# A decoder layer on 8 cores: the decay-weighted keys read out of PSUM by ScalarE instead of VectorE

### What is the reference?

```python
def step(S, inp):
    qt, kt, vt, bt, gt = inp
    S = S * jnp.exp(gt)[..., None, None]
    for i in range(nh):                                   # nh = 3
        ki, vi, bi = (kt[:, :, i], vt[:, :, i], bt[:, :, i])
        kS = jnp.einsum('bhd,bhde->bhe', ki, S)
        S = S + bi[..., None, None] * (ki[..., None] * (vi - kS)[:, :, None, :])
    o = jnp.einsum('bhd,bhde->bhe', qt, S)
    return (S, o)
```

### Which lines change?

`weighted_keys` goes from VectorE's program to ScalarE's. One product over 96 x 512 elements, with `kend` broadcast along the row, becomes four activations over 96 x 128 elements with `kend` as their scale per partition. The semaphore `ks_v` becomes `ks_a`, and ScalarE waits besides for `norm_v`, which says that `kend` is written. In ScalarE's steady step the first half stands behind `outer_weights` and ahead of `root_sums`, the second behind the last `outer_block` and ahead of `stage_v` and `first_turned`; on VectorE they stood behind `refined_turned` and behind `n_and_weights(q, 1)`.

```diff
@@ ScalarE @@
+                    def weighted_keys(g):
+                        act.wait_ge(s["norm_v"], 4 * itn + 4)
+                        act.wait_ge(s["kt_ps"], 2 * itn + g + 1)
+                        if state:
+                            act.wait_ge(s["su_ps"], 2 * ((CH - 1) * b + c) + g + 1)
+                        for j in range(G):
+                            h = G * g + j
+                            ins = A(Ks[:, h, :], bank[1][0:L, P * j:P * j + P], ACT.Copy, scale=kend[n % SLOTS][:, h:h + 1])
+                        ins.then_inc(s["ks_a"], 1)
...
                         power(3)
+                        weighted_keys(0)
                         outer_block(0, 2, 3, "r02_ps", "rf_a")
                         blocks(q)
                         stage_v(m)
                         first_turned(q)
+                        weighted_keys(1)
                         return
...
                     if back:
                         outer_weights()
+                        weighted_keys(0)
                     if state:
                         root_sums()
...
                     if back:
                         outer_block(0, 2, 3, "r02_ps", "rf_a")
+                        weighted_keys(1)
                     if back and front:
                         stage_v(m)
...
@@ TensorE (also in start, scores) @@
                     def outer(g):
                         pe.wait_ge(s["y_a"], 2 * it + g + 1)
-                        pe.wait_ge(s["ks_v"], 2 * it + g + 1)
+                        pe.wait_ge(s["ks_a"], 2 * it + g + 1)
...
                     def keys(g):
                         if g == 1:
-                            pe.wait_ge(s["ks_v"], 2 * itn + 1)
+                            pe.wait_ge(s["ks_a"], 2 * itn + 1)
                         elif state:
-                            pe.wait_ge(s["ks_v"], 2 * itn)
+                            pe.wait_ge(s["ks_a"], 2 * itn)
...
@@ VectorE @@
-                    def weighted_keys(g):
-                        hs = slice(G * g, G * g + G)
-                        v.wait_ge(s["kt_ps"], 2 * itn + g + 1)
-                        if state:
-                            v.wait_ge(s["su_ps"], 2 * ((CH - 1) * b + c) + g + 1)
-                        v.tensor_tensor(Ks[:, hs, :], bank[1][0:L, :].rearrange("r (h d) -> r h d", d=P),
-                                        kend[n % SLOTS][:, hs].unsqueeze(2).to_broadcast([L, G, P]), ALU.mult).then_inc(s["ks_v"], 1)
...
                         sums(3)
-                        weighted_keys(0)
                         wn(0, 1)
                         sums(4)
                         turned(q)
                         inverse_turned()
-                        weighted_keys(1)
                         return
...
                         refined()
                         refined_turned()
-                        weighted_keys(0)
...
                     if stage:
                         n_and_weights(q, 1)
-                    if back:
-                        weighted_keys(1)
                     if front:
                         sums(4)
```

More of the change, by code:

```diff
@@ L267, in build @@
             proj_ps raw_a prod_a tap_v conv_v add_p
-            silu_a vsilu_a sq_p norm_ps norm_v vnorm_p p1_ps kt_ps vt_ps dd_p x_v vn_a ks_v
+            silu_a vsilu_a sq_p norm_ps norm_v vnorm_p p1_ps kt_ps vt_ps dd_p x_v vn_a ks_a
             nc_a mt_v nm0_a np0_p r1_p nr_ps np_a nm_v r_v it_p16 im_p it32_v er_ps er_v rd_ps rd_v rd_p rdt_v wt_p wt_ps wt_a r12_ps r12_a r01_a r01_ps r02_ps rf_a
@@ L1559, in chunks @@
                     if c == CH - 1 and more:
-                        pe.wait_ge(s["ks_v"], 2 * CH * (b + 1))
+                        pe.wait_ge(s["ks_a"], 2 * CH * (b + 1))
                         start(b + 1)
@@ L1594, in scores @@
                         pe.wait_ge(s["rf_a"], CH * BATCHES)
-                        pe.wait_ge(s["ks_v"], 2 * CH * BATCHES)
+                        pe.wait_ge(s["ks_a"], 2 * CH * BATCHES)
                 for g in range(XG):
```

### What does the profiler show before the change?

How to read it: one execution, slowest core, us unless ns; L and a number is a source line. 1 busy time by engine, 2 the same in 40 slices (tenths; PEclk the granted TensorE clock), 3 DMA queues, 4 the chain that set the end, 5 groups by cost and what they waited for, 6 DMA issues and landing times.

```text
span 557.5 us, 20038 instructions; the slowest of 8 cores (547.4 to 557.5 us)
## 1 busy us (share of the span) xinstructions
PE 493.5 (89%) x8402; PEld 420.7 (75%) x8402; DVE 418.7 (75%) x1182; ACT 353.3 (63%) x957; POOL 264.6 (47%) x286
## 2 busy tenths in 40 slices
PE   6879988899899999978999888989999997888895
PEld 6758766688888888766878677878888885667774
DVE  0978996678888876086799875878888626798875
ACT  1857775566677664446678654767766547596842
POOL 1416597268666642052169846656775335000030
PEclk7979999699999999989999978989999999889999
DMA  7224295000000020003642000000000600000000
GB/s 213 76 76 151 78 275 159 3 5 3 4 4 4 4 79 9 1 0 88 232 153 76 1 4 4 4 3 4 4 6 3 228 2 2 0 1 0 1 21 19
DMA packets 7337, 27.82 MB, mean 50 GB/s; under 512 B 764, under 2 KB 3024, under 8 KB 4944
## 3 DMA queue, kind: packets, MB, share of 16 engines
q1 hardware_dynamic: 7056, 26.43, 14.6%
q10 hardware_dynamic: 192, 0.12, 0.1%
HBM read 24.99 MB, written 1.55 MB: 48 GB/s over the span
## 4 chain that ended last, share of the span: by engine, by line
PE 55%; DVE 20%; ACT 11%; issue 7%; POOL 4%; DMA 1%; POOLq 0%; SPq 0%; DVEq 0%; ACTq 0%
PE bank L1188 9%; DVE co L1862 6%; PE bank L1373 6%; PE bank L1425 5%; PE bank L1382 5%; PE bank L1283 4%; PE bank L1316 4%; PE bank L1407 3%; PE bank L1417 3%; PE bank L1231 2%; PE bank L1395 2%; PE bank L1326 2%; ACT state_all L722 2%; PE bank L1266 1%; ACT co L709 1%
## 5 line engine op out<-in xcount | busy, mean ns | idle before, releaser
L1188 PE MATMUL bank<-xT,w_part 128*128 128x256 f32 x512 | 123.6, 399 | 9.0 <-DVE co L1862 4.8
L1188 PEld LDWEIGHTS bank<-xT,w_part 128*128 128x128 f32 x512 | 100.1, 200 | 28.5 <-issue 9.5
L1862 DVE SCALAR_TENSOR_TENSOR co<-bank,first_table,co 128x253 f32<-128x253 f32 (+2 forms) x252 | 100.3, 472 | 27.7 <-ACT co L709 27.7
L801 ACT ACTIVATE desk<-bank 96x256 f16<-96x256 f32 x64 | 23.9, 374 | 60.3 <-PE bank L1316 60.3
L709 ACT ACTIVATE co<-bank,first_table 128x256 f32<-128x256 f32 x112 | 46.1, 486 | 24.6 <-PE bank L1188 24.5
L1933 DVE STREAM_TRANSPOSE desk<-desk 96x256 f16<-96x256 f16 x64 | 28.1, 440 | 27.3 <-ACT desk L801 27.1
L438 POOL TENSOR_TENSOR state_all<-state_all 128x512 f32<-128x512 f32 x14 | 17.7, 1267 | 64.2 <-ACT state_all L722 64.2
L516 POOL TENSOR_TENSOR r_and_v<-space,ones 32x256 f32<-32x256 f32 x48 | 34.5, 719 | 15.5 <-PE bank L1373 9.0
L1911 DVE SCALAR_TENSOR_TENSOR state_all<-bank,e_in,r_and_v 128x128 f32<-128x128 f32 x128 | 35.3, 337 | 8.5 <-PE bank L1425 8.3
L1316 PE MATMUL bank<-desk 32*32 32x64 f16 (+1 forms) x1920 | 33.1, 186 | 8.8 <-issue 3.2
L1316 PEld LDWEIGHTS bank<-desk 32*32 32x32 f16 x1920 | 23.7, 93 | 20.6 <-issue 16.8
(11 more groups left out here) (313 smaller groups left out, 1273.9 us busy)
## 6 DMA issues: line engine op xcount, KB each, us to landing
w_part<-in_w_parts SPq DMA_DIRECT2D x17, 1024.0 KB, 5.9
w_part<-in_w_parts SPq DMA_DIRECT2D x4, 256.0 KB, 7.2
w_o<-in_w_o SPq DMA_DIRECT2D x1, 1024.0 KB, 10.2
xT<-in_xT SPq DMA_DIRECT2D x2, 256.0 KB, 5.0
xwk<-in_xwk SPq DMA_DIRECT2D x1, 512.0 KB, 10.9
xwq<-in_xwq SPq DMA_DIRECT2D x1, 512.0 KB, 12.4
xwo<-in_xwo SPq DMA_DIRECT2D x1, 512.0 KB, 14.3
x_tok<-in_x SPq DMA_DIRECT2D x2, 256.0 KB, 11.1
```

The lines of the kernel that those rows point to most:

```text
L1188: ins = MM(bank[proj_bank(b, n, q)][:, T * j:T * j + T], w_bank[e][:, q, k, DH * j:DH * j + DH], xT[:, k, :], start=(k == 0), stop=(k == K ...
L1862: v.scalar_tensor_tensor(o, src[:, j, 0:T - late_by], conv_w[:, tile, k:k + 1], o, ALU.mult, ALU.add).then_inc(s["tap_v"], 1)
```

### How fast was the old version?

| | before |
|---|---|
| time, median of 3 runs | 559.95 us (559.69 to 563.26) |
| profiled execution, its own time | 559.25 us |
| its span on the slowest core (core 2) | 557.5 us |
| PE matmul, busy | 493.5 us (89%) |
| PE weight load, busy (overlaps PE) | 420.7 us (75%) |
| DVE (VectorE), busy | 418.7 us (75%) |
| ACT (ScalarE), busy | 353.3 us (63%) |
| POOL (GpSimd), busy | 264.6 us (47%) |
| chain that ended last, by engine | PE 55%, DVE 20%, ACT 11%, issue 7%, POOL 4% |
| `weighted_keys` (L1949) on DVE | 32 products, 21.7 us, 679 ns each |

### Did it help?

Run time went up by 2.4%.

The changed kernel took 575.04 us (median of 4 runs, 572.55 to 581.73); beside it the kernel before took 561.61 us (median of 4). The ratio is 1.0245, with a 95% interval of 1.0198 to 1.0292: slower by some 13 us. The ratio leaves out slow executions, in which one die ran at a lower clock than the other. The profiled execution took 574.56 us.

The account below looks back on a forecast made before the run. TensorE was taken to set the pace in the recurrence's steady steps. Ten steps of 0.9 us gave 9 us, plus about 1 for edges and outputs, minus about 2 for gaps: 559.95 + 8 = 568 us, range 560 to 575.

Parts of the forecast that it names:

- slower by over 1%: Whole kernel: the outcome of the changed kernel taking over 1% longer than the kernel before, given a chance of 0.66.
- The stall of about 0.9 us a step, counted once: TensorE's next key transposes wait about 0.9 us for the second group; the equally late first power is the same stall.
- The first group: Copies ahead of ScalarE's root sums: 1.09 us, of which 0.55 falls into idle time, pushing ScalarE back by 0.54 us.
- VectorE's relief worth nothing: VectorE loses a 0.69 us product twice per step; VectorE is not the limit, so most of this frees idle time.
- About 1 us for edges and late outputs: Added to the recurrence's stalls: about 1 us for the edges and the outputs' scaling, late by up to 0.54 us.
- 2 us off for TensorE's existing gaps: About 2 us subtracted for stalls that fall into TensorE's existing gaps, read as 1.03 us a step.
- From one core to the slowest of eight: Whole kernel: the summed step costs, 8 us, were added directly to the 559.95 us before, with no term for the clock.

### Why was the prediction wrong?

The prediction was 568 us with a range of 560 to 575, slower by over 1% as the likeliest case; the kernel took 575.04 us, and the kernel before 561.61 us beside it. The direction and the mechanism on one core were right, some terms were mis-sized, and one step, from one core to the slowest of eight, failed. Of the 7.0 us above the forecast, 1.7 lie in the time before (it had started from 559.95 us), 1.2 in the cost per core (9.2 us in place of 8) and 4.2 in what came on top of it on the slowest core.

**The main cause.** The second group of four copies stands in ScalarE's program between its copy of the last block of the triangular inverse and its copy that feeds the next inverse's first power, where ScalarE works without a gap and TensorE is waiting. There 1.1 us of copies make TensorE stand still. With that half alone on ScalarE, the cores lost 9.2 us at equal clock (core spans of all runs read at a mean granted clock of 0.96), as much as with both halves; with the first half alone they lost 1.6 us. In six full-clock steps of one core the span went from 95.56 to 100.91 us, while TensorE's busy time went from 92.30 to 92.92 us: of the 5.35 us, 4.73 are idle time. That cost per core is 9.2 of the 13.4 us between 561.61 and 575.04; the other 4.2 came on the slowest cores, two of which ran at 0.81 of full clock in the profiled execution.

**The stall of about 0.9 us a step, counted once.** The prediction expected TensorE's next key transposes, which may not overwrite the bank before the second group has read it, to wait about 0.9 us, and took the equally late first power as the same stall. On the full-clock core the six steps became 0.89 us longer on average, but the transposes' own wait was 0.41 us in a steady step. The rest lay in smaller waits elsewhere, so that the size of the step came out near 0.9 us is in part luck. That the wait moves to another reader of ScalarE's copies was borne out: idle copies at the same places, for which nobody waits, put 0.56 us ahead of the first power, and the second group moved ahead of the last block's copy put 1.06 us ahead of the matmuls that need that copy. Both cost more than the change (+13.6 and +14.2 us at equal clock).

**The first group.** The prediction let it fall into 0.55 us of ScalarE's idle time ahead of the outputs' root sums and be late by 0.54 us, a part of the second group's stall. At full clock the root sums were 0.49 us late. But with the first group alone on ScalarE the cores lost only 1.6 ± 1.8 us, and with the second group alone the full 9.2 ± 1.8 and the same 0.41 us a step at the transposes, so that its lateness adds to that stall was not borne out.

**VectorE's relief worth nothing.** Right within the error: with two idle products a step put back on VectorE the changed kernel took 1.6 us more at equal clock, no more than the error. VectorE was spared 21.7 us of products and waited 21.3 us longer for ScalarE's copies of the powers.

**About 1 us for edges and late outputs, 2 us off for TensorE's existing gaps.** Neither was borne out on the full-clock core. The outputs' transposes waited 0.3 us for ScalarE in six steps before and after. The gaps before were 3.26 us in six steps, 0.5 us a step where the prediction had read 1.03 in one step, and grew to 7.99, so they hid little of the stalls. The sum, ten steps of 0.9 us and these two, 9 + 1 - 2 = 8 us, lies at the edge of the measured 9.2 ± 1.2: the gross 9 was close, and the two corrections together took off too much.

**From one core to the slowest of eight.** This is the step that failed. The prediction added the cost per step to the time before as if the slowest core ran at the clock it had before, so a lower clock was put at nothing, without a reason. The kernel before, plus 9.2 us, would be 561.61 + 9.2 = 570.8 us; the other 4.2 us are on top of what the change costs a core. In the profiled execution two cores were granted 0.81 of full speed for 148 and 158 us: these were the slowest, with 572.5 and 569.2 us, and the other six took 557.7 to 566.4 us, where the slowest core before took 557.5. The split is an estimate, as in another of the four executions the slowest core, 570.5 us, had a mean clock of 0.945. The Trainium skill ("TensorE: Matmul & The Clock Gate", Seeing it yourself) tells of a peak-current limit that takes a whole die to 13/16 of 2.4 GHz. The trace agrees on the level (0.81); but two of the four cores of the die had it, not all, and the measurement decides. Whether the change itself brings more of these stretches stays open. All eight recorded executions of the changed kernel had cores with a mean clock under 0.94, and ten of fifteen of the kernel before; in one later series the kernel before reached a median of 583.81 us with no change at all.

### What carries over to other kernels?

Before work is moved to an engine with a lower busy share, look in one step's timeline for the stretch where that engine works without a gap up to a hand-over that the limiting engine awaits: here work placed there cost 9.2 us, and the same amount of work placed ahead of a wait 1.6 us. Reordering the work inside such a stretch moved the wait to another reader, which had even less slack (14.2 us). A forecast for the slowest of eight cores needs an allowance for the clock beside the cost per core.

### What did the runs show of the hardware?

TensorE's granted clock has a level of 0.81 beside 1.00 and 0.50. In the traces it came on both cores of a pair (0 and 1, 2 and 3, 4 and 5, 6 and 7) at nearly the same time, on one pair in the changed kernel's first trace and on all four at once in the first sequence of the kernel with idle copies on ScalarE. Its stretches lay at three places of the program: about 70 to 232 us, 271 to 449 us, and from 482 us to the end. In the changed kernel core 7, at 0.81 for some 90 us of it, needed 128.4 us from the first to the last key transposes of the second sequence, and core 0, with no 0.81, 120.7 us.

A ScalarE copy of 96 x 128 elements with a scale per partition took 391 ns from SBUF and 357 ns from PSUM.
